# Graph layer: a table of scaled input rows instead of projected rows, with the 256x256 product moved behind the neighbour sums

### Which function is being tuned?

```python
xn = layernorm(x)                       # per row of 256
support = xn @ W                        # 256 x 256
r_D = sigmoid(support @ a2)             # one gate per row
out = segment_sum((r_D * support)[col] * ew[:, None], row)
sumnorm = segment_sum(ew * r_D[col, 0], row)
out = out / sumnorm[:, None]
l_D = softplus(out @ a1)
out = elu(max(out, 0) + l_D * min(out, 0))
x = x + out
# then a slice attention layer on layernorm(x): 8 heads, 64 slices,
# logits -> softmax over slices -> slice sums -> attention of slices -> output product
```

### What does the change do?

The table no longer holds gated projected rows, but `gain * (x - mean)` with `gain = gate / std`, and the gate. For the gate only the product with the vector W·a2 is left in front: one column of a PSUM bank for each block, worked up in four chunks of blocks (DVE, ACT's exponential, DVE). The scaling of the rows is shared by ACT (even blocks) and POOL (odd blocks), from the resident input. W is applied behind the sums: in the block loop PE turns the 128x256 sum with two transposes, ACT copies it, PE multiplies it by W (two matmuls of 256 columns), ACT copies it into `ag`. In PE's order the turn stands ahead of `turn_weights`, the product ahead of `sums`. DVE's selection of one-hot weights is cut at 6 instead of 5 and 9. 13 instead of 7 pairs of blocks are crossed ahead of group 1, and the bias preparation moves from group 4 to the end of the sorting.

```diff
-FIRST = 7
-GB = 8
+FIRST = 13
+GB = 18
+CUTS = (0, 7, FIRST, FIRST + PER, NPAIR)
+NCH = len(CUTS) - 1
...
 # POOL
-            def gated(p):
...
-                    pool.tensor_scalar(Gt[:, b % GB, 0:F], Gt[:, b % GB, 0:F], sm[:, k, q + 3:q + 4], None,
-                                       ALU.mult).then_inc(s_gt, 1)
+            def scaled(j):
+                lo, hi = chunk(j)
+                pool.wait_ge(s_gr, j + 1)
...
+                    pool.tensor_copy(Gt[:, b % GB, F:GW], gate[:, b:b + 1])
+                    pool.tensor_scalar(Gt[:, b % GB, 0:F], res[:, b, :], mean[:, b:b + 1], gain[:, b:b + 1],
+                                       ALU.subtract, ALU.mult).then_inc(s_gt[1], 1)
...
 # DVE, ahead of the loop: a gate for each pair becomes two steps for each chunk
-                v.tensor_scalar(sm[:, 0:n, q + 1:q + 2], sm[:, 0:n, q:q + 1], 1.0, None, ALU.add)
...
+            def opened(j):
+                lo, hi = chunk(j)
+                dve.wait_ge(s_gm, CUTS[j + 1])
+                v.tensor_tensor(score[:, lo:hi], score_bank(j)[:, lo:hi], nrs[:, lo:hi], ALU.mult).then_inc(s_g1, 1)
+            def closed(j):
...
+                step(v.tensor_tensor(gain[:, lo:hi], gate[:, lo:hi], rstd[:, lo:hi], ALU.mult))
...
-                if g == 4:
-                    bias()
...
+            bias()
             dve.wait_ge(s_longt, 1)
...
 # ACT, ahead of the loop
-                    a.copy(Gt[:, b % GB, :], bank[support_bank[b % 4]][:, 0:GW]).then_inc(s_gv, 1)
...
+                    a.copy(Gt[:, b % GB, F:GW], gate[:, b:b + 1])
+                    a.activation(Gt[:, b % GB, 0:F], res[:, b, :], ACT.Identity,
+                                 bias=shift_[:, b:b + 1], scale=gain[:, b:b + 1]).then_inc(s_gt[0], 1)
...
 # PE, ahead of the loop
-                    mm(o, xT1[:, p % 2, k * F:k * F + P], Wg[:, 0, :], True, False)
-                    mm(o, xT1[:, p % 2, k * F + P:(k + 1) * F], Wg[:, 1, :], False, True).then_inc(s_gm, 1)
+                    o = score_bank(j)[:, b:b + 1]
+                    mm(o, xT1[:, p % 2, k * F:k * F + P], Wg[:, 0, F:GW], True, False)
+                    m = mm(o, xT1[:, p % 2, k * F + P:(k + 1) * F], Wg[:, 1, F:GW], False, True)
...
 # DVE, block loop
                 dve.wait_ge(s_ev, b + 1)
...
+                step(v.reciprocal(col(RI), ag[:, F:GW]))
+                if b < LAST:
+                    select(b + 1, 6, TQ)
...
             def gnn(b):
-                step(v.reciprocal(col(RI), ag[:, F:GW]))
+                dve.wait_ge(s_zc, b + 1)
...
-                if b < LAST:
-                    select(b + 1, 9, TQ)
...
 # ACT, block loop
             def main(b):
+                act.wait_ge(s_at, b + 1)
...
+                a.copy(pos[:, :], agb).then_inc(s_ac, 1)
+                act.wait_ge(s_z, b + 1)
+                a.copy(ag[:, 0:F], agg).then_inc(s_zc, 1)
...
 # PE, block loop
+            def turn_sum(b):
+                pe.wait_ge(s_ev, b + 1)
+                for c in range(2):
+                    t = nc.tensor.transpose(agb[:, c * P:(c + 1) * P], ag[:, c * P:(c + 1) * P], ident[:, :])
+                t.then_inc(s_at, 1)
+
+            def project(b):
+                pe.wait_ge(s_ac, b + 1)
+                pe.wait_ge(s_wl, 32)
+                mm(agg, agT[:, 0, :], Wl[:, 0, :], True, False)
+                mm(agg, agT[:, 1, :], Wl[:, 1, :], False, True).then_inc(s_z, 1)
...
                     segment(b + 1, 0, 1)
+                turn_sum(b)
                 if b >= 3:
                     turn_weights(b - 3)
                 if b:
                     segment(b + 1, 1, 2)
+                project(b)
                 if b >= 3:
                     sums(b - 3, 0, 2)
```

More of the change, by code:

```diff
@@ L165, in build @@
         st6 = carve(6 * NB).rearrange("p (b s) -> p b s", s=6)
-        var, lnv, rstd, std, nrs, nwt = carve(NB), carve(NB), carve(NB), carve(NB), carve(NB), carve(NB)
+        var, lnv, rstd, nrs, nwt = carve(NB), carve(NB), carve(NB), carve(NB), carve(NB)
+        mean, score, gate, gain, shift_ = carve(NB), carve(NB), carve(NB), carve(NB), carve(NB)
         bxr = scan[0:3, 0:HG]
+        bxf = slotf[0:3, 0:HG]
         bxh = carve(HG // 2, BF16)[0:3, :]
@@ L356, in build @@
         s_gr = sem("s_gr")
+        s_vec = sem("s_vec")
+        s_wl = sem("s_wl0")
+        s_at = sem("s_at")
+        s_ac = sem("s_ac")
+        s_z = sem("s_z")
+        s_zc = sem("s_zc")
         s_prod = sem("s_prod")
@@ L404, in build @@
         s_gx = sem("s_gx")
-        s_gt = sem("s_gt")
-        s_gd = [sem(f"s_gd{k}") for k in range(GB)]
-        s_gv = sem("s_gv")
+        s_gt = [sem(f"s_gt{k}") for k in range(2)]
+        s_gd = [sem(f"s_gd{k}") for k in range(NCH)]
         s_pt = sem("s_pt")
@@ L534, in turn_bank @@
             return bank[5] if b == LAST - 1 else bank[7]
-        built = [(0, u) for u in range(TQ)] + [(1, u) for u in range(9)]
+        built = [(0, u) for u in range(TQ)] + [(1, u) for u in range(6)]
         for b in range(NB):
-            built += [(b + 1, u) for u in range(9, TQ) if b + 1 < NB] + [(b + 2, u) for u in range(9) if b + 2 < NB]
+            built += [(b + 1, u) for u in range(6, TQ) if b + 1 < NB] + [(b + 2, u) for u in range(6) if b + 2 < NB]
         SEEN = {t: NT1 + i + 1 for i, t in enumerate(built)}
@@ L545, in turn_of, with chunk, chunk_of, score_bank @@
             return FIRST + (g - 1) * PER + i
+        def chunk(j):
+            return 2 * CUTS[j], min(NB, 2 * CUTS[j + 1])
+        def chunk_of(b):
+            return sum(b // 2 >= c for c in CUTS) - 1
+        def score_bank(j):
+            return bank[7 - 4 * (j % 2)]
+        def stored(j):
+            lo, hi = chunk(j)
+            return s_gd[j], 16 * (hi - lo)
         def tile_of(n):
@@ L612, in _ @@
             sp.dma_start(res[0:TAIL, LAST, :], x[LAST * P:N, :]).then_inc(s_x[1], 16)
[L615 to L622, removed]
+            for b in range(NB):
+                sp.wait_ge(s_gt[b % 2], b // 2 + 1)
+                sp.dma_start(gtab[b * P:(b + 1) * P, :], Gt[:, b % GB, :]).then_inc(s_gd[chunk_of(b)], 16)
             def heads(i, lo, hi, sem):
@@ L681, in _ @@
             sp.sem_inc(s_free, 1)
+            sp.wait_ge(s_ovd, 1)
+            for k in range(2):
+                sp.dma_start(Wl[:, k, :], W[k * P:(k + 1) * P, :]).then_inc(s_wl, 16)
             def load_ov(b, k, start=False):
@@ L692, in load_own @@
                 sp.dma_start(rows[:, OWN, :], gtab[b * P:(b + 1) * P, :]).then_inc(s_ownr, 16)
-            for k in range(GB):
-                sp.wait_ge(s_gd[k], 16 * len(range(k, NB, GB)))
+            for j in range(NCH):
+                sp.wait_ge(*stored(j))
             for b in range(NB):
@@ L757, in fetch1 @@
                         bass.IndirectOffsetOnAxis(ap=ring1[:, n:n + 1], axis=0)).then_inc(s_row[turn(n)], 16)
-            def gated(p):
[L760 to L763, removed]
-                pool.sem_inc(s_tick, 1)
-                for k, b in enumerate(blocks(p)):
-                    pool.tensor_scalar(Gt[:, b % GB, 0:F], Gt[:, b % GB, 0:F], sm[:, k, q + 3:q + 4], None,
-                                       ALU.mult).then_inc(s_gt, 1)
-            send(0)
[L770 to L780, removed]
+            def scaled(j):
+                lo, hi = chunk(j)
+                pool.wait_ge(s_gr, j + 1)
+                pool.sem_inc(s_tick, 1)
+                for b in range(lo, hi):
+                    if b % 2 == 0:
+                        continue
+                    if b >= GB:
+                        pool.wait_ge(*stored(chunk_of(b - GB)))
+                        pool.sem_inc(s_tick, 1)
+                    pool.tensor_copy(Gt[:, b % GB, F:GW], gate[:, b:b + 1])
+                    pool.tensor_scalar(Gt[:, b % GB, 0:F], res[:, b, :], mean[:, b:b + 1], gain[:, b:b + 1],
+                                       ALU.subtract, ALU.mult).then_inc(s_gt[1], 1)
+            send(0)
+            scaled(0)
+            scaled(1)
+            send(1)
+            scaled(2)
+            send(2)
+            scaled(3)
+            send(3)
+            for j in range(NCH):
+                pool.wait_ge(*stored(j))
             for g in range(G1 + 1, NG):
@@ L996, in place, with dots @@
                                 ALU.min, ALU.max).then_inc(s_idx0, 1)
[L998 to L1003, removed]
-                v.tensor_scalar(sm[:, 0:n, q + 1:q + 2], sm[:, 0:n, q:q + 1], 1.0, None, ALU.add)
[L1005 to L1012, removed]
-            def pair(g, i):
-                if g <= G1:
-                    gate(turn_of(g, i) - 3)
+            def opened(j):
+                lo, hi = chunk(j)
+                dve.wait_ge(s_gm, CUTS[j + 1])
+                v.tensor_tensor(score[:, lo:hi], score_bank(j)[:, lo:hi], nrs[:, lo:hi], ALU.mult).then_inc(s_g1, 1)
+            def closed(j):
+                lo, hi = chunk(j)
+                dve.wait_ge(s_gx, j + 1)
```

(75 more changed lines are left out.)

62 lines of the change are left out of this document (25 added, 37 removed).

### Where does the old version spend its time?

One profiled execution on the slowest core, in us unless ns is written; L12 is line 12 of the kernel. 1 busy time (PEld: TensorE's weight loads), 2 busy tenths in 40 slices (PEclk: granted clock), 3 DMA queues, 4 the chain that ended last, 5 costly groups with the idle time before them and its releaser, 6 DMA issues.

```text
span 1393.6 us, 22400 instructions
## 1 busy us (share of the span) xinstructions
PE 1177.9 (85%) x6239; PEld 908.7 (65%) x6239; DVE 1034.0 (74%) x2696; ACT 544.4 (39%) x1992; POOL 898.1 (64%) x895
## 2 busy tenths in 40 slices
PE   3788688878889889798988988978898888988998
PEld 2678587777788778475655555555555555646887
DVE  8877999999898997618777777777768677775222
ACT  3346255555444455003333333333334333343232
POOL 0277677777777777766777777777777777770000
PEclk9889899999999999859999999999999999999999
DMA  8112345575555555736544445644444444441122
GB/s 270 44 65 73 51 131 146 144 156 151 147 149 143 141 143 144 143 80 123 134 118 126 127 119 126 128 127 122 122 122 124 127 118 127 128 116 38 38 75 71
DMA packets 163422, 166.44 MB, mean 119 GB/s; under 512 B 84677, under 2 KB 135897, under 8 KB 163308
## 3 DMA queue, kind: packets, MB, share of 16 engines
q0 software_dynamic: 39712, 108.02, 29.5%
q1 hardware_dynamic: 102428, 37.71, 11.5%
q10 hardware_dynamic: 21168, 19.35, 4.5%
HBM read 136.86 MB, written 28.14 MB: 118 GB/s over the span
## 4 chain that ended last, share of the span: by engine, by line
PE 44%; POOL 16%; issue 12%; DMA 11%; DVE 7%; ACT 7%; POOLq 2%; ACTq 0%; SPq 0%; DVEq 0%
PE bank L1737 43%; POOL rows L848 16%; DMA rows<-gated_rows_dram,ring_i 8%; ACT big L1520 5%; POOLq L840 2%; DMA overflow_sums_dram<-ovr 2%; DVE big L983 1%; PE bank L1802 1%; DVE big L937 1%; DMA rows<-gated_rows_dram,lg 1%; DVE big L1069 0%; ACT ovr L1575 0%; DMA big<-in_edge_weight_dram 0%; DVE big L953 0%; DVE big L961 0%
## 5 line engine op out<-in xcount | busy, mean ns | idle before, releaser
L1737 PE MATMUL bank<-rows,S 128*128 128x257 f32 (+1 forms) x2254 | 605.2, 397 | 103.3 <-DMA rows<-gated_rows_dram,ring_i 81.5
L848 POOL DMA_INDIRECT rows<-gated_rows_dram,ring_i x516 | 509.4, 987 | 168.1 <-issue 145.1
L1737 PEld LDWEIGHTS bank<-rows,S 128*128 128x128 f32 x2254 | 404.2, 193 | 259.3 <-DMA rows<-gated_rows_dram,ring_i 153.1
L755 POOL DMA_INDIRECT rows<-gated_rows_dram,lg x294 | 290.8, 989 | 100.6 <-issue 73.7
L1737 PE MATMUL bank<-big 128*104 128x128 f32 (+3 forms) x1824 | 223.7, 285 | 62.6 <-ACT big L1520 52.6
L1737 PEld LDWEIGHTS bank<-big 128*104 128x104 f32 (+2 forms) x1824 | 219.2, 191 | 72.9 <-issue 70.4
L1520 ACT ACTIVATE big<-big 128x52 f32<-128x52 bf16 x768 | 180.0, 324 | 13.6 <-ACT ovr L1575 13.6
L1306 DVE TENSOR_SCALAR S<-iota,lof,srec 128x128 f32<-128x128 f32 x588 | 166.8, 357 | 0.5 <-PE bank L1737 0.4
L1317 DVE TENSOR_TENSOR ag<-bank,ovr 128x257 f32<-128x257 f32 x49 | 20.9, 426 | 153.8 <-PE bank L1737 153.8
L1737 PE MATMUL bank<-Wxs,xT 128*128 128x512 f32 x196 | 105.4, 664 | 0.2 <-ACT xT L1666 0.2
L1633 ACT ACTIVATE bc<-bc 128x1 f32<-128x1 f32 x49 | 9.9, 203 | 233.8 <-DVE bc L1346 233.8
(11 more groups left out here) (261 smaller groups left out, 1430.2 us busy)
## 6 DMA issues: line engine op xcount, KB each, us to landing
overflow_sums_dram<-ovr ACTq DMA_DIRECT2D x98, 128.5 KB
rows<-gated_rows_dram,ring_i POOLq DMA_INDIRECT x516, 2.9
gated_rows_dram<-rows SPq DMA_DIRECT2D x49, 128.5 KB, 2.4
ovr<-overflow_sums_dram SPq DMA_DIRECT2D x49, 128.5 KB, 2.5
rows<-gated_rows_dram SPq DMA_DIRECT2D x49, 128.5 KB, 2.2
out_dram<-S SPq DMA_DIRECT2D x48, 128.0 KB, 1.7
rows<-gated_rows_dram,lg POOLq DMA_INDIRECT x294, 3.2
res<-in_x_dram SPq DMA_DIRECT2D x1, 4352.0 KB
```

Source lines behind the costliest of these rows:

```text
L755: pool.indirect_dma_start(rows[:, turn(n), :], None, gtab[:, :], bass.IndirectOffsetOnAxis(ap=ring1[:, n:n + 1], axis=0)).then_inc(s_row[t ...
L848: pool.indirect_dma_start(rows[:, slot(b, u), :], None, gtab[:, :], bass.IndirectOffsetOnAxis(ap=ring_i[:, b // CH % 2, n:n + 1], axis=0)) ...
L1737: return nc.tensor.matmul(o, l, r, start=start, stop=stop, skip_group_check=True)
```

### How fast was the old version?

| what | value |
|---|---|
| median of 3 runs | 1398.46 us (1391.57 to 1399.8) |
| profiled execution: its time, its span | 1395.39 us, 1393.6 us |
| mean granted PE clock | 0.948 of full speed |
| PE busy | 1177.9 us (85%) |
| DVE busy | 1034.0 us (74%) |
| POOL busy | 898.1 us (64%) |
| ACT busy | 544.4 us (39%) |

### What was expected?

It took DVE's work to bound the lightened groups and POOL's gathers the block loop, with PE becoming equally full. 1398 - 22 (groups) + 14 (loop) + 5 (end) = 1395, put at 1393 us for a possibly fuller gain; range 1366 to 1424.

### Faster or slower?

The kernel now needs 0.69% less time.

The changed kernel takes 1387.35 us (median of 12 runs, 1383.57 to 1397.82), the kernel before 1398.43 us (12 runs, 1391.57 to 1402.02): ratio 0.9931, 95% interval 0.9907 to 0.9955. In a second series it took 1389.9 us (10 runs) against 1397.43 us (20 runs), ratio 0.9965, interval 0.9938 to 0.9992. The ratios are those of the means; the medians differ by 11.1 and 7.5 us. So the change saves 0.3 to 0.7%, some 5 to 10 us.

A forecast was written before the change was run, and what follows sets the result against it.

The forecast's parts named there:

- within 1%: Whole kernel: time within 1% of before, chance 0.38; faster by over 1% 0.36, slower by over 1% 0.26.
- The groups fall to 15 to 18 us a turn, 22 us saved: Groups 1 to 4: a turn falls from 24 us to DVE's 15 to 18, about 22 us saved over four.
- one-column products take little: Groups 1 to 4, PE: dropping 257-column products frees some 11 us in each of the first two turns; one-column ones cost little.
- the fall of the clock: Groups 1 to 4: the saving could be less if the clock falls once PE is less busy; no size given.
- Group 5 onwards is only shifted: Behind the first stage: all that follows waits for it, so the 6 us or so of each of four turns are real.
- PE and POOL become equally full, 0.3 us a block, 14 us: Block loop: PE's added 1.4 us a block just fits; rubbing with POOL adds 0.3 us a block, 14 us over 49.
- 4 to 5 us at the end: End of the block loop: turn, product and two copies of the last sum lie open, adding 4 to 5 us.
- Bias preparation 1 or 2 us: End of the sorting: the bias preparation moved there may cost 1 or 2 us.
- The strongest rival: Block loop: PE becomes the limit, waits cost 0.8 us, 1 us more a block, about 1420 us; no chance of its own.

The follow-up runs named there:

- first profile: First profiled execution of the unaltered changed kernel, the slowest of its twelve runs: 1397.82 us, span 1396.0 us.
- second profile: The same changed kernel profiled once more, unaltered: 1384.05 us, span 1382.3 us; median of that series 1389.9 us, ratio 0.9965 to the kernel before.

### Why the prediction came out right, and what in it was wrong

The forecast was 1393 us, range 1366 to 1424, with "within 1%" the likeliest case; 1387 us lies in it and the change is 0.3 to 0.7%. Its sum had three terms: -22 for the stage that builds the table, +14 for the block loop, +5 for the end. Measured they are -5 to -10, -1 and +0.5. The first was 12 to 17 us too good, the other two together about 20 us too bad. The errors cancelled, so that the number came out is luck. Two more stretches that the forecast took as unchanged differ between single profiles, by +5 to +10 us and by 0 to -6 us; that either is an effect of the change is not shown.

**Main cause of the measured outcome.** The kernel is 5 to 10 us faster because the stage that builds the table ends 5 to 10 us earlier (first gather of a table row at 155.3 and 152.0 us in two profiles of the changed kernel, 156.0 and 157.1 in two with the same front, 162.0 in the one before), and because the product that was moved into the block loop costs nothing there. With the turn, the product and both copies taken out of the loop, the kernel took 1389.8 us against 1389.9 with them, and the loop 629.7 against 628.6 us. Most of what the lighter first stage should have given did not come: the narrow products save half of what was counted on, PE's clock fell, and DVE waits as long as before. How much of the shortfall is whose was taken apart only for the clock, and there in part.

**"The groups fall to 15 to 18 us a turn, 22 us saved": the size failed.** A turn is the work on one group of edge columns; in the first ones PE also crosses six pairs of blocks. The turns, from the first placing flags of one group (DVE's one-hot flags, by which PE puts the edges in their places) to the next, were 24.0, 24.0, 19.5 and 21.7 us before and 22.7, 23.2, 16.2 and 23.8 us after (first profile). The forecast had all four at 24 us to begin with; only the first two were. So the four turns gave 3.2 us, and 4.6 in the second profile, instead of 22. The other 3.3 and 5.3 us were won ahead of group 1, whose flags start at 78.8 and 76.8 us instead of 82.1, a place for which the forecast had no term. One step that failed is "one-column products take little". The eight records of a pair took 1.90 us with 257 columns at full clock. With one column they took 0.95 us at full clock and 1.71 us at half; each still loads 128 columns of weights, and these load records fill as much time as the products (0.97 us for eight at full clock). The Trainium skill's page "TensorE: Matmul & The Clock Gate", section "LDWEIGHTS (loading the stationary operand)", says that a weight load is paid by its columns, whatever the depth. The trace agrees only in the direction: at full clock the eight load records of a pair took 0.97 us with 128 columns and 0.74 us with one; no run varies the depth.

The clock is the second step, and the larger on PE. Before, the granted clock was 1.00 (2.4 GHz) from 82 to 130 us; in the changed kernel it was 0.71 on average, that is, it went back and forth between 1.2 and 2.4 GHz, and from 56 to 80 us of the second profile it stood at 0.50, although PE's records fill 26 of the 26 us from 40 to 66 in the first profile. PE was full of instructions, but of short ones. Before, a pair took 2.18 us of PE at full clock (126.58 to 128.76 us in its timeline). After, it took 1.29 us at full clock, which is 0.9 us saved, and 2.46 us at half clock, which gives 1.2 us back. The prediction had the fall of the clock as a caution and gave it no number. With the two operands of the narrow products exchanged, one column loaded and 128 streamed past it, the clock was 1.00 from 40 to 66 us:

```profile
40.00:66.00 26.00, 26.00 (x182) 25.78 (x181) 19.72 (x71) 7.51 (x17) 1.17 (x1) 0.72 0.01 3
40.00:66.00 26.00, 24.28 (x204) 18.00 (x202) 22.17 (x80) 8.12 (x18) 3.19 (x5) 1.00 0.01 3
```

(First the changed kernel, first profile, then the exchanged one: PE, PEld, DVE, ACT, POOL, clock, DMA share, GB/s.) A pair then took 1.56 us, more than the 1.29 at full clock without the exchange, and yet the first two turns took 21.2 and 22.0 us and the first gather came at 149.3 us, 3 to 8 us earlier than in the four profiles above. So, by one profile, the clock accounts for some 3 to 8 of the 12 to 17 us that were missing. The columns were still worth taking away: with the wide products put back beside the narrow ones the clock was 1.00 from 66 to 130 us, and the kernel took 1412.3 us.

What else holds the first stage is seen in the waits from 60 to 176 us, one line of the kernel before and then the first profile of the changed one:

```profile
DVE sm L1004 <- ACT sm L1556: 14.8, 9, 3.2
...
POOL rows L791 <- DVE big L1035: 17.9, 1, 17.9
POOL rows L791 <- DMA gated_rows_dram<-rows: 16.8, 2, 10.5
DVE big L1027 <- PE bank L1766: 14.6, 2, 7.6
...
DVE big L1143 <- DMA srec<-sorted_edges_dram: 7.1, 1, 7.1
```

(Engine, tile and line that waited, for whom; us in all, times, longest.) DVE stands 7 us in each of groups 2 and 3 until PE has the last score of the chunk, and 7.1 us in group 5 for the first sorted list; POOL stands 16.8 us until a chunk of table rows is stored and its buffers are free. The prediction took a turn to be what DVE is busy. But before, DVE waited 14.8 us in this window for ACT's exponential, in nine pieces, one for a pair; after, it waits 14.6 us for PE's scores, in two pieces, one for a chunk. The waiting changed its partner and did not shrink. With POOL scaling only one block in four, the first gather stayed at 153.2 us, so POOL's scaling alone is not what holds it. In both profiles of the changed kernel the chain that ends at the first gather goes through PE until 115 us, the store of a chunk of table rows, POOL's scaling, POOL's send (147.8 us in the first) and the sorted list (153.6 us); which link would give most was not tried.

**"Group 5 onwards is only shifted": an unsaid step, and open.** All later stages were taken to move with the first. But the 20 turns from group 5 to group 25 took 385.1 and 380.9 us in the two profiles of the changed kernel, 375.6 before. In each of these groups PE waits 2.3 to 3.5 us for flags ahead of 32 products, and behind that wait the clock is sometimes at half: the 32 products then take 5.4 or 6.7 us instead of 3.7. From 200 to 250 us the clock was 0.82 and 0.83 in the changed kernel and 0.96 before. With idle products, and in part a tile's own products, in the wait the clock was 0.99 from 200 to 500 us and the 20 turns took 363.2 us. So the length of this stretch goes with the clock. That the change lengthens it is not shown: the changed kernel with edits elsewhere gave 384.5 us (product left out of the loop), 375.7 (wide products put back), 373.5 (POOL scaling one block in four) and 381.7 us (operands exchanged) for these turns, the kernel before has a single profile, and in it too the 32 products took 5.4 us in about every second turn.

**"PE and POOL become equally full, 0.3 us a block, 14 us": wrong term, right reading of the limit.** POOL was rightly named as what sets the loop, 0.97 us a gather and 0.3 us between two (the block came to 13.1 us by the takes, 13.4 forecast), and the added work was rightly priced (1.4 us forecast, 1.5 measured). The allowance for two full engines in each other's way was a guess and is zero: the loop took 630.0 us before and 628.6 us after. PE did not become full: from 700 to 1100 us its busy share rose only from 86% to 92%, at a granted clock of 0.98 before and 1.00 after (0.99 with the product left out). POOL's waits for PE were 17.8 us before and 17.7 us after, of 500. The other path, from DVE through PE and ACT back to DVE, got longer by two copies, and the loop did not get longer with it. In the first profile, one block:

```profile
815.71 0.43 DVE L1341 TENSOR_TENSOR ag<-bank,ovr 128x257 f32<-128x257 f32 x1 [1.24 <-PE bank L1766]
...
816.19 0.44 PE L2025 MATMUL bank<-ident,ag 128*128 128x128 f32 x2
...
816.37 1.63 DVE L1330 TENSOR_SCALAR S<-iota,lof,srec 128x128 f32<-128x128 f32 x6
...
816.66 0.37 ACT L1658 COPY pos<-bank 128x256 f32<-128x256 f32 x1 [1.73 <-PE bank L2025]
...
817.34 1.03 PE L1766 MATMUL bank<-srec,pos 128*128 128x256 f32 x4
...
818.40 0.37 ACT L1660 COPY ag<-bank 128x256 f32<-128x256 f32 x1 [1.36 <-PE bank L1766]
...
818.80 0.48 DVE L1371 SCALAR_TENSOR_TENSOR neg<-ag,bc,a1b 128x256 f32<-128x256 f32 x1 [0.81 <-ACT ag L1660]
```

From the take (815.71) to the use of the multiplied sum (818.80) go 3.1 us. PE fills its part with `turn_weights` and a tile, DVE with six selections, and DVE waits 0.81 us.

**"4 to 5 us at the end": wrong.** From the last take to the end it took 136.1 us before and 136.6 after. With the turn, the product and the copies left out it took 136.1 us as well. The lone way of the last block, which the forecast priced as lying open, is thus worth 0.5 us at most; what covers it was not looked for. **"Bias preparation 1 or 2 us":** not seen. From the placing flags of group 25 to the loop's first gather it took 31.7 us before and 32.0 and 31.8 us after.

**The strongest rival**, that PE becomes the limit of the loop and the time about 1420 us, is refuted by the same two loops of 628.6 and 629.7 us.

### What carries over to other kernels?

Work may be moved into a loop for nothing if another engine sets its pace and the receiving engine waits in it: read the idle time and its releaser, and don't add an allowance for crowding that no row shows; here it was worth nothing. A matrix product with one column is not a small one if 128 columns of weights are loaded for it: here its records took half of what those with 257 columns took. A lighter stage may lose its clock: price the instructions that remain at half clock too, and when an edit seems to make them cheaper, compare the prices at the same clock. And before a turn is priced at what one engine is busy, look at what that engine waits for: if the change only exchanges one wait for another, the turn stays.

### What was not expected of the hardware?

- PE with records end to end stood at half clock for part of the time: 26.0 us busy of 26.0 (40 to 66 us, first profile) at a granted clock of 0.72, mostly with one-column products and transposes. With 128 columns streamed past one loaded column the clock in the same stretch was 1.00, with PE busy for 24.3 us. The page "TensorE: Matmul & The Clock Gate" of the Trainium skill, section "What's actually happening", lets the clock go by how busy PE has been; here the busy share of the records does not foretell it.
- Extra work made a stretch faster: with six idle products in each of these waits of PE, and in some a held tile's products, the 20 groups took 363 us instead of 381 to 385.
- POOL's scaling of a block, 1.21 us alone, took 4.85 us where DVE worked on its placing flags: 78.53 to 83.38 us on POOL, and 78.76 to 82.45 us on DVE in the first profile. The Trainium skill's page "SBUF — State Buffer", section "Who interferes with whom", says that a DVE instruction with two SBUF inputs contends with a GpSimd instruction that reads SBUF; this DVE instruction has two, and the trace agrees.
- The stretch from the loop's first gather to the first take was 48 to 49 us in five profiles and 43 to 46 us in three, with the clock at 0.5 for parts of it in all. It makes 6 of the 14 us between the two profiles of the changed kernel. Its cause was not looked for.
